# New orders for the four engines and a new PSUM bank table in a transformer layer on one core

**Profile.** The page is one execution under the profiler, slowest core; times in us unless marked ns, Lnnn a source line. Parts: engine busy times, 40 slices in busy tenths (PEclk is TensorE's granted clock), DMA queues, the critical chain, the costliest instruction groups (busy, mean ns, idle before and its releaser), DMA issues.

```text
span 318.3 us, 10097 instructions
## 1 busy us (share of the span) xinstructions
PE 307.6 (97%) x3186; PEld 268.4 (84%) x3186; DVE 278.0 (87%) x1117; ACT 248.9 (78%) x848; POOL 227.9 (72%) x305
## 2 busy tenths in 40 slices
...
GB/s 201 316 7 0 3 0 4 2 3 1 2 2 2 2 2 4 0 3 3 18 2 3 3 16 3 2 18 3 2 1 4 19 0 21 2 2 4 2 0 49
...
## 3 DMA queue, kind: packets, MB, share of 16 engines
...
q10 hardware_dynamic: 288, 0.20, 0.2%
...
## 4 chain that ended last, share of the span: by engine, by line
PE 72%; POOL 13%; issue 7%; DVE 5%; DMA 1%; ACT 1%; POOLq 0%; DVEq 0%; ACTq 0%
PE bank L606 10%; PE bank L399 8%; PE bank L400 7%; PE bank L583 7%; PE bank L401 7%; PE bank L571 7%; POOL prob L1019 6%; PE bank L568 4%; PE bank L469 3%; PE bank L459 3%; PE bank L460 2%; PE bank L417 2%; PE bank L448 2%; PE bank L526 2%; PE bank L527 2%
## 5 line engine op out<-in xcount | busy, mean ns | idle before, releaser
L1019 POOL TENSOR_TENSOR prob<-prob,row_inv 128x256 f32<-128x256 f32 (+1 forms) x128 | 103.5, 838 | 33.9 <-DVE row_inv L921 33.8
L719 ACT ACTIVATE prob<-neg_s,neg_max 128x256 f32<-128x256 f32 x128 | 64.1, 501 | 0.0
L717 ACT ACTIVATE prob<-neg_s,neg_max 128x128 f32<-128x128 f32 x128 | 50.8, 397 | 13.8 <-DVE neg_max L897 13.2
L897 DVE CUSTOM_DVE_ANT_0 neg_s<-bank,mask 128x256 f32<-128x256 f32 x128 | 53.7, 420 | 0.0
L606 PE MATMUL bank<-early,v 128*64 128x256 f32 (+1 forms) x512 | 46.0, 330 | 0.1
L606 PEld LDWEIGHTS bank<-early,v 128*64 128x64 f32 x512 | 32.2, 137 | 13.1 <-issue 3.4
L931 DVE TENSOR_TENSOR qk<-bank,bqk 128x512 f32<-128x512 f32 x64 | 42.0, 681 | 0.9 <-PE bank L401 0.8
L571 PE MATMUL bank<-qk 64*128 64x256 f32 x256 | 38.6, 377 | 0.0
L895 DVE CUSTOM_DVE_ANT_0 neg_s<-bank,mask 128x128 f32<-128x128 f32 x128 | 36.4, 284 | 1.8 <-PE bank L571 1.7
L399 PE MATMUL bank<-rt_hi,wqkv_hi 128*128 128x256 f32 x128 | 37.2, 290 | 0.1
L400 PE MATMUL bank<-rt_hi,wqkv_lo 128*128 128x256 f32 x128 | 36.1, 282 | 0.0
...
## 6 DMA issues: line engine op xcount, KB each, us to landing
...
```

Of the source, the lines that this page charges most:

```text
L717: nc.scalar.activation(prob[:, r, e, 0:P], neg_s[:, m % SCORE_BUFS, e, 0:P], ACT.Exp, bias=neg_max[:, q, 2 * e:2 * e + 1], scale=-1.0, acc ...
L719: nc.scalar.activation(prob[:, r, e, P:SC], neg_s[:, m % SCORE_BUFS, e, P:SC], ACT.Exp, bias=neg_max[:, q, 2 * e + 1:2 * e + 2], scale=-1. ...
L897: nc.vector.tensor_tensor_reduce(out=neg_s[:, m % SCORE_BUFS, e, P:SC], in0=S[:, P:SC], in1=mask[:], scale=-SCORE_SCALE, scalar=3e38, op0= ...
L1019: nc.gpsimd.tensor_tensor(pr, pr, inv, ALU.mult).then_inc(p_norm, 1)
```

**Old kernel.**

| | before |
|---|---|
| time, median of 3 runs | 320.98 us (320.28 to 321.02) |
| span of the profiled execution | 318.3 us |
| time of the profiled execution itself | not recorded; the runs above lie 2.0 to 2.7 us over its span |
| PE matmul busy | 307.6 us (97%), 3186 instructions |
| PE weight load busy | 268.4 us (84%) |
| DVE busy | 278.0 us (87%), 1117 instructions |
| ACT busy | 248.9 us (78%), 848 instructions |
| POOL busy | 227.9 us (72%), 305 instructions |

**Reference program.**

```python
def _L0_attn_a_ref(x, ...):          # N = 256, D = 128
    Q, K, V = _proj(x, Wq, ...), _proj(x, Wk, ...), _proj(x, Wv, ...)   # sigmoid(4 * (batchnorm(x @ W) - 1))
    t_Q = T_MAX * (1.0 - Q.mean(axis=-1, keepdims=True))
    t_K = T_MAX * (1.0 - K.mean(axis=-1, keepdims=True))
    delta_t = t_Q - jnp.swapaxes(t_K, 1, 2)
    f_stdp = A_STDP * jnp.exp(-jnp.abs(delta_t) / TAU_STDP)
    A = jnp.where(delta_t < 0, f_stdp, -f_stdp) + W_OFF
    return A @ V @ Wo + bo

def _L0_attn_b_ref(residual, ...):   # H = 16 heads, A = 64
    q, k, v = (jnp.einsum('bsd,hda->bhsa', residual, W) + b for W, b in ...)
    scores = jnp.einsum('bhsa,bhta->bhst', q, k) * scale
    pattern = jax.nn.softmax(jnp.where(causal, scores, -100000.0), axis=-1)
    z = jnp.einsum('bhst,bhta->bhsa', pattern, v)
    return jnp.einsum('bsha,had->bsd', z, Wo) + bo

def _L0_ffn_ref(x, w_gate, w_up, w_down):   # HIDDEN = 384, int weights times 1/127
    return (silu(x @ wg.T) * (x @ wu.T)) @ wd.T

x = x + _L0_attn_a_ref(_layernorm(x), ...)
x = x + _L0_ffn_ref(_layernorm(x), ...)
x = x + _L0_attn_b_ref(_layernorm(x), ...)
x = x + _L0_ffn_ref(_layernorm(x), ...)
```

**Patch.** All four lists of `ORDER` and the digits of `BANKS` are replaced by others, which came out of a search over whole schedules. The jobs are the same, each once, and so is the code that carries them out: only their order on PE, ACT, DVE and POOL and the banks change. The start and the end of each list and the banks of some jobs are shown here; the parts between differ in the same manner.

```diff
--- before.py
+++ after.py
 ORDER = {
     "PE": """
-        hot.0 hot.1 hot.2 hot.3 hot.4 lntA.0 hot.5 qkv1.0 qkv0.0 qkv2.0 mean.0 lntA.1 vwo.0 hot.6 hot.7 hot.8 qkv1.1 aout.0
-        qkv0.1 hot.9 hot.10 mean.1 qkv2.1 lntF.0 hot.11 hot.12 gF0.0 gF1.0 lntA.2 gF2.0 bo.0 dbF.0 qkv2.2 qkv1.2 vwo.1 qkv0.2
-        vwo.2 aout.1 lntB.0 hot.13 hot.14 qk.0 qk.1 qk.2 scores.0 scores.1 scores.2 lntF.1 v1.0 qk.3 qk.4 qk.5 gF2.1 gF1.1 gF0.1
...
-        transposes.56 v0.7 qk.60 qk.61 qk.62 scores.59 scores.60 scores.61 v1.7 gP2.5 qk.63 otA.6 otB.6 transposes.57
-        transposes.58 scores.62 scores.63 transposes.59 gP1.5 otr.6 v3.7 sum.57 sum.59 transposes.60 transposes.61 transposes.62
-        transposes.63 sum.61 sum.63 pre0.0 lntP.6 pre1.0 out0.7 out1.7 gP2.6 gP1.6 dnP.5 gP0.6 hot.15 lntP.7 hot.16 hot.17 gP0.7
-        gP1.7 gP2.7 dnP.6 dbP.5 hot.18 dbP.6 dbP.7
+        hot.0 hot.1 hot.2 hot.3 hot.4 hot.5 hot.6 lntA.0 hot.7 hot.8 qkv0.0 qkv1.0 qkv2.0 mean.0 hot.9 hot.10 hot.11 lntA.1
+        vwo.0 aout.0 hot.12 qkv2.1 qkv0.1 qkv1.1 lntF.0 mean.1 hot.13 gF0.0 gF1.0 gF2.0 bo.0 lntA.2 dbF.0 qkv2.2 qkv1.2 vwo.1
+        hot.14 qkv0.2 vwo.2 lntB.0 aout.1 qk.0 qk.1 qk.2 scores.0 scores.1 scores.2 lntF.1 qk.3 v3.0 gF0.1 qk.4 gF1.1 qk.5 qk.6
...
+        scores.58 transposes.55 sum.53 sum.55 v0.7 qk.61 qk.62 v1.7 scores.59 scores.60 scores.61 transposes.56 qk.63 gP2.5
+        otA.6 otB.6 transposes.57 scores.62 transposes.58 scores.63 transposes.59 sum.57 otr.6 v3.7 gP1.5 transposes.60
+        transposes.61 sum.59 transposes.62 transposes.63 sum.61 sum.63 lntP.6 pre1.0 pre0.0 out1.7 out0.7 gP0.6 gP1.6 dnP.5
+        gP2.6 hot.15 lntP.7 hot.16 hot.17 gP0.7 gP1.7 gP2.7 hot.18 dbP.5 dnP.6 dbP.6 dbP.7
     """,
     "ACT": """
-        lntA.0 qkv1.0 qkv0.0 qkv2.0 w1.0 lntA.1 dist.0 w3.0 w4.0 vwo.0 qkv0.1 qkv1.1 oh.0 lntF.0 qkv2.1 gF0.0 gF1.0 w0.0 gF2.0
-        dist.1 lntA.2 w5.0 qkv2.2 w2.0 vwo.1 qkv1.2 vwo.2 lntB.0 qkv0.2 exp0.0 lntF.1 exp1.0 exp1.1 v1.0 exp0.1 gF2.1 gF1.1
...
-        exp0.57 exp0.58 sum.53 sum.55 hhP0.5 v0.7 pt0.56 exp1.58 exp0.59 exp0.60 gP2.5 exp1.59 exp1.60 exp1.61 v1.7 ot.6 pt0.57
-        pt0.58 exp0.61 exp0.62 pt0.59 exp1.62 exp1.63 exp0.63 gP1.5 sum.57 v3.7 pt0.60 hhP1.5 pt0.61 pt0.62 pt0.63 hhP2.5 sum.59
-        sum.61 sum.63 lntP.6 gP1.6 gP2.6 gP0.6 hhP1.6 lntP.7 hhP0.6 hhP2.6 gP0.7 gP2.7 gP1.7 dnP.5 dnP.6
+        lntA.0 qkv0.0 qkv1.0 w0.0 qkv2.0 dist.0 lntA.1 w5.0 vwo.0 w3.0 w4.0 w2.0 qkv2.1 qkv1.1 qkv0.1 lntF.0 gF0.0 w1.0 gF1.0
+        gF2.0 dist.1 lntA.2 qkv2.2 vwo.1 oh.0 lntB.0 qkv0.2 vwo.2 qkv1.2 exp0.0 lntF.1 exp1.0 exp1.1 gF0.1 exp0.1 gF1.1 exp0.2
...
+        exp1.58 sum.55 v0.7 exp0.57 exp0.58 v1.7 exp0.59 exp1.59 exp1.60 pt0.56 gP2.5 exp0.60 exp0.61 exp1.61 ot.6 pt0.57 pt0.58
+        exp0.62 exp1.62 pt0.59 exp1.63 exp0.63 hhP0.5 sum.57 v3.7 pt0.60 pt0.61 pt0.62 hhP2.5 pt0.63 sum.59 sum.61 gP1.5 sum.63
+        lntP.6 hhP1.5 gP1.6 dnP.5 gP2.6 gP0.6 lntP.7 hhP1.6 hhP2.6 gP0.7 hhP0.6 gP2.7 gP1.7 dnP.6
     """,
     "DVE": """
-        lnsA.0 ga.0 xnA.0 lnsA.1 lntA.0 gb.0 mean.0 sign.0 lntA.1 w4.0 wf.0 aout.0 lnsF.0 lnsA.2 xnF.0 bv.0 lntF.0 mean.1 gF0.0
-        gF1.0 gF2.0 w0.0 sign.1 lntA.2 dbF.0 lnsB.0 w2.0 xnB.0 lnsA.3 lntB.0 aout.1 lnsF.1 bo.0 qk.0 qk.1 qk.2 mask.0 mask.1
...
-        mask.60 mask.61 qk.63 inverse.59 inverse.60 gP2.5 pt1.57 pt1.58 mask.62 inverse.61 mask.63 pt1.59 otr.6 inverse.62
-        lnsP.6 inverse.63 gP1.5 pt1.60 pt1.61 pt1.62 pt1.63 lntP.6 out0.7 out1.7 lnsP.7 gP1.6 xnP.7 gP0.6 lntP.7 gP2.6 gP0.7
-        gP2.7 gP1.7 dbP.5 dbP.6 dbP.7
+        lnsA.0 xnA.0 ga.0 lntA.0 gb.0 lnsA.1 wf.0 mean.0 sign.0 w0.0 lntA.1 bv.0 aout.0 lnsF.0 lnsA.2 xnF.0 w4.0 lntF.0 mean.1
+        gF0.0 gF1.0 gF2.0 bo.0 sign.1 lntA.2 dbF.0 lnsB.0 w2.0 xnB.0 lnsA.3 lntB.0 aout.1 lnsF.1 qk.0 qk.1 qk.2 mask.0 mask.1
...
+        inverse.59 gP2.5 qk.63 inverse.60 pt1.56 pt1.57 mask.62 inverse.61 mask.63 inverse.62 pt1.58 pt1.59 otr.6 inverse.63
+        pt1.60 pt1.61 lnsP.6 pt1.62 pt1.63 lntP.6 gP1.5 out1.7 out0.7 lnsP.7 gP1.6 xnP.7 gP2.6 lntP.7 gP0.6 gP0.7 gP2.7 gP1.7
+        dbP.5 dbP.6 dbP.7
     """,
     "POOL": """
-        lnsA.0 ga.0 xb.0 lnsA.1 sv.0 stdp.0 lnsF.0 lnsA.2 w3.0 xb.1 xb.2 w1.0 stdp.1 sv.1 sv.2 lnsB.0 lnsF.1 lnsA.3 w5.0 norm.0
-        norm.1 hlF2.1 hlF1.1 hlF0.1 norm.2 norm.3 lnsB.1 stdp.2 norm.4 norm.5 norm.6 norm.7 lnsF.2 norm.8 lnsA.4 norm.9 hlF1.2
-        ol.0 sv.3 bo.0 hlF2.2 hlF0.2 xb.3 xb.4 norm.10 norm.11 norm.12 lnsB.2 stdp.3 norm.13 lnsP.0 lnsF.3 norm.14 norm.15
-        norm.16 bo.1 norm.17 lnsA.5 hlF1.3 bo.2 hlF0.3 sv.4 hlF2.3 norm.18 norm.19 lnsB.3 norm.20 norm.21 xb.5 hlP2.0 stdp.4
-        lnsP.1 norm.22 hlP0.0 hlP1.0 norm.23 norm.24 lnsF.4 lnsA.6 norm.25 sv.5 norm.26 lnsA.7 hlF1.4 hlF0.4 hlF2.4 norm.27
-        stdp.5 bo.3 hlP2.1 hlP0.1 sv.6 hlP1.1 lnsB.4 norm.28 norm.29 norm.30 lnsF.5 xb.6 lnsP.2 norm.31 norm.32 norm.33 hlF2.5
...
-        hlP2.3 lnsF.7 norm.46 norm.47 norm.48 norm.49 norm.50 norm.51 hlP0.4 hlP2.4 hlF2.7 hlF1.7 hlF0.7 bo.6 hlP1.4 lnsP.5
-        lnsB.7 norm.52 norm.53 norm.54 norm.55 norm.56 hlP0.5 norm.57 norm.58 norm.59 norm.60 norm.61 norm.62 norm.63 hlP2.5
-        lnsP.6 bo.7 hlP1.5 lnsP.7 hlP1.6 hlP0.6 hlP2.6
+        lnsA.0 ga.0 lnsA.1 sv.0 xb.0 stdp.0 lnsF.0 w5.0 lnsA.2 w3.0 stdp.1 xb.1 sv.1 sv.2 lnsB.0 w1.0 lnsA.3 lnsF.1 ol.0 xb.2
+        norm.0 xb.3 norm.1 hlF2.1 hlF1.1 hlF0.1 norm.2 norm.3 lnsB.1 stdp.2 norm.4 norm.5 norm.6 norm.7 lnsF.2 bo.0 bo.1 lnsA.4
+        norm.8 norm.9 norm.10 hlF2.2 sv.3 hlF1.2 hlF0.2 norm.11 norm.12 lnsB.2 stdp.3 norm.13 lnsP.0 lnsF.3 norm.14 norm.15
+        norm.16 lnsA.5 hlF1.3 norm.17 hlF0.3 hlF2.3 sv.4 xb.4 norm.18 norm.19 lnsB.3 bo.2 hlP2.0 norm.20 norm.21 hlP0.0 lnsP.1
+        stdp.4 norm.22 hlP1.0 norm.23 norm.24 lnsF.4 lnsA.6 sv.5 norm.25 hlP2.1 hlF0.4 hlF2.4 hlF1.4 hlP1.1 hlP0.1 xb.5 norm.26
+        norm.27 stdp.5 lnsB.4 norm.28 norm.29 norm.30 lnsF.5 bo.3 sv.6 xb.6 lnsP.2 norm.31 hlF2.5 norm.32 lnsA.7 hlF1.5 hlF0.5
...
+        lnsF.7 norm.46 norm.47 norm.48 norm.49 norm.50 norm.51 hlF2.7 hlF0.7 hlF1.7 hlP0.4 hlP2.4 hlP1.4 lnsP.5 lnsB.7 norm.52
+        norm.53 norm.54 norm.55 norm.56 norm.57 norm.58 bo.6 norm.59 norm.60 norm.61 norm.62 norm.63 bo.7 lnsP.6 hlP2.5 hlP0.5
+        hlP1.5 lnsP.7 hlP1.6 hlP2.6 hlP0.6
     """,
 }
 BANKS = {
-    "lntA": "43744110",
-    "qk": "7631203135230723034310356756652560030343450156466342075124604260",
-    "s0": "2060356056052407024263061362157003041253650270173561373531707117",
-    "s1": "1547613771423032357354642573046274310521241725511032564276445324",
-    "t0": "3405541371761713102325235774312767753046256250567403152535636176",
-    "t1": "6712760262216626025437104261465515601753437032040242205204364204",
-    "sum": "0501030605050604000604000404030405060706040701050603060107030104",
-    "lntP": "20406134",
-    "gP2": "03066435",
-    "gP1": "60374524",
-    "gP0": "35262352",
-    "dnP": "4514010",
-    "dbP": "35335207",
-    "out1": "00000000",
-    "hot": "0321002000014120001",
...
+    "lntA": "21062307",
+    "qk": "5726047674212417314753767253147651710262751601207242643404305162",
+    "s0": "1344300732145476173661347560173561747557610737502316627352025050",
+    "s1": "6075172357500740034223034272004172153604403421761777560271276332",
+    "t0": "3566670462126601705753105353603241647554456255320434144111417162",
+    "t1": "0741241131354567076111234764335002754376722334563101363440765647",
+    "sum": "0501060303010601000603060204010706000106010603040406060404030507",
+    "lntP": "51721227",
+    "gP2": "37451522",
+    "gP1": "42370044",
+    "gP0": "54320715",
+    "dnP": "0032651",
+    "dbP": "41445637",
+    "out1": "00000005",
+    "hot": "4710510163352100347",
...
 }
```

More of the change, by code:

```diff
@@ L56 @@
[L56 to L75, removed]
@@ new lines @@
+        gF2.1 v2.0 mean.2 scores.3 scores.4 scores.5 qk.7 v1.0 v0.0 dnF.1 transposes.0 transposes.1 transposes.2 dbF.1
+        transposes.3 scores.6 scores.7 sum.1 sum.3 lntB.1 lntA.3 aout.2 v3.1 qk.8 qk.9 qk.10 qk.11 qkv1.3 v0.1 transposes.4
+        transposes.5 transposes.6 scores.8 scores.9 transposes.7 sum.5 scores.10 scores.11 sum.7 lntF.2 qk.12 qk.13 gF2.2 v2.1
+        gF1.2 qkv0.3 qkv2.3 qk.14 transposes.8 scores.12 scores.13 transposes.9 gF0.2 otA.0 otB.0 mean.3 dnF.2 qk.15 vwo.3 dbF.2
@@ new lines @@
+        v1.1 transposes.10 transposes.11 scores.14 scores.15 sum.9 sum.11 transposes.12 lntB.2 lntA.4 otr.0 aout.3 qk.16 v2.2
+        qk.17 qk.18 v0.2 transposes.13 scores.16 scores.17 sum.13 lntP.0 lntF.3 v3.2 qk.19 gP2.0 gF1.3 v1.2 transposes.14
+        transposes.15 scores.18 scores.19 transposes.16 sum.15 gF0.3 qk.20 gF2.3 qkv0.4 qkv1.4 qkv2.4 qk.21 qk.22 scores.20
+        scores.21 transposes.17 dnF.3 gP0.0 otA.1 dbF.3 gP1.0 otB.1 transposes.18 scores.22 transposes.19 mean.4 qk.23 vwo.4
@@ new lines @@
+        lntB.3 otr.1 lntA.5 sum.17 qk.24 scores.23 transposes.20 qk.25 sum.19 transposes.21 scores.24 scores.25 sum.21 aout.4
```

(42 more changed lines are left out.)

97 lines of the change are left out of this document (46 added, 51 removed).

**Estimate beforehand.** The prediction took TensorE (PE) to bound the kernel through most of its span. From 320.98 us it took 2.0 for the hidden POOL and issue stretch and 0.5 for start and end, giving 318.5 us, range 314.5 to 322.5.

**After the run.** The edit hardly moved the run time (-0.23%).

The changed kernel took 320.14 us as the median of 16 executions (319.38 to 321.16), the kernel before 320.92 us on the same chip (320.28 to 321.18, 16). The ratio is 0.9977, with a 95% interval of 0.9968 to 0.9986: 0.8 us faster, and a third of the 2.5 us that were forecast. A second comparison of the same pair gave 0.9989 (0.9981 to 0.9998), 320.01 against 320.28 us.

What follows compares the result with a forecast made beforehand.

Steps and rivals of the forecast that it cites:

- only time in which PE isn't fed could be won: Whole kernel: no instruction is added or removed, so savings can only be unfed PE time; PE is visibly idle 10.7 us.
- 2 us lay hidden where the chain of waits ran through POOL: Up to 231.6 us, chain through POOL's normalisations and issue: an order keeping POOL ahead wins back 2 us.
- PE bounds the kernel: Most of the span: PE's matmuls are busy 307.6 of 318.3 us, and 72% of the chain lies on PE.
- the start and the end would give 0.5 us: First 16 us and last 6.3: order of steps hardly changes, so 0.5 us is counted for both together.
- The rival: Lists followed strictly: one more stretch of waits, 2.4 us, nothing won elsewhere, 323.4 us; slower by over 0.3% given 0.23.

**Why the prediction was right in direction and wrong in size.**

The prediction was faster by 2.5 us, to 318.5 us. The new orders and banks took 320.14 us against 320.92, faster by 0.8 us with a ratio of 0.9977 (0.9968 to 0.9986). A second comparison gave 0.9989 (0.9981 to 0.9998). The direction was right, and the time lies in the range of 314.5 to 322.5 us; the size was three times too large. With 0.23% the gain stayed within the 0.3% to which the forecast had given a chance of 0.19, against 0.58 for more.

**That only time in which PE isn't fed could be won** held for the whole, as no work was added or removed: PE's busy time is 307.6 us before and 307.9 after. It missed that PE's busy time also depends on the order: in the middle it grew from 267.40 to 268.37 us.

**That 2 us lay hidden where the chain of waits ran through POOL** was the step that failed. The chain of before had 13% on POOL and 7% on issue. Its longest stretch there is 42 us, from 189.48 to 231.60 us (the forecast, which looked at it from 200 us on, called it some 30). The new order did what the step asked for: the chain after has 92% on PE and 2% on POOL. But the long middle, from the first attention step to the last weighted sums, took 268.8 us instead of 268.5. The main cause is that POOL's path was level with PE's own and didn't hold it up: over those 42 us PE was busy for 41.75, and at their end it had been idle for 0.16 us. In the whole middle PE was idle for 1.09 us, so the 2 us were more than there was to fill; the new order filled 0.64 us of it, and PE's own stream became 0.97 us longer. With the normalisations cut short, which takes 54 of POOL's 228 us of work away, the kernel before wins 1.2 us in all. With the order as it was, that is all that a POOL with a quarter less to do was worth, and it is less than the 2 us that were to come from the order alone. The error was to read pieces of a chain as delay. Their length says how long the last path to arrive was; what it costs is how much later it arrived than the next one, and that is the idle time of PE at the end of it.

**That PE bounds the kernel** held only in part. With one product of the value projections left out, 7.5 us of PE's work, the kernel before wins 1.8 us, and 5.8 us came back in the middle, 2.3 of them as idle time of PE and the rest inside its busy stretches. PE and the loop through DVE, ACT and POOL are within 1 or 2 us of each other, so an order that helps one of them meets the other. Long delays did become rarer: by jobs, those of over 0.15 us beyond the pace of their kind add up to about 3 us between 60 and 300 us before, and to about 1.7 after; but small ones, spread over many jobs, took their place.

**That the start and the end would give 0.5 us** was about half of what they gave, and missed what came with it. From the first real transposes to the first attention step the changed kernel is 0.6 us shorter, and from the last weighted sums to the end 0.4; with the middle's 0.3 the other way, 0.7 us. By the profiles that is the gain, all of it outside the middle. Part of it is given back ahead of the first real transposes. Seven identity jobs (transposes of the identity whose result nobody reads) stand there instead of five. PE runs identity transposes at first at one every 0.21 us and later at one every 0.11, and gets there at a moment that differed from 5.1 to 8.0 us between two executions of this one kernel; the forecast had taken the clock as fully granted there. In the kernel before the first real transposes waited for their input until 6.8 us anyway (6.70 to 6.82 us in all five profiles of kernels with this start, though PE sped up between 6.4 and 8.0 us in them); in the changed one they start at 6.7 us when PE speeds up early and at 8.0 when it does so late. A gain of 0.7 us less a loss of 0 to 1.2 agrees with medians 0.8 and 0.3 us under those of before in the two comparisons, though one profile of before is thin ground for a tenth of a us. With two of the seven jobs moved behind the first real transposes these started at 6.59 us and the times scattered over 0.6 us instead of 1.25, but the median was 320.28 us, as before, since the two jobs then stood ahead of the first projection.

**The rival**, one more stretch of waits of 2.4 us and 323.4 us in all, did not occur in the changed kernel. Something like it did in a mixture: with the old start joined to the new rest the kernel took 322.1 us, 1.8 above the kernel before beside it, with a wait of 1.7 us for a bank at the joint. With that bank changed the profiled execution took 321.9 us, with a wait of 1.85 us for a part of the weights that the old start prepares late; the median was 323.4 us, but the 1.5 us between the two came in executions with a granted clock of 0.995, and no trace shows where. The sensitivity that the rival spoke of is real.

What stays open: how much of the gain comes from the lists and how much from the banks, which weren't tried apart; what made PE's own stream in the middle 0.97 us longer; and each half of the change by itself, since neither could be joined to the other kernel's half without a new wait. The new start with the old rest gave 0.9996 (0.9987 to 1.0005), with a wait of 0.86 us for a bank at its joint that the changed kernel doesn't have.
